# A transformer block on one core: early weight split, block-ordered q and k, paired value stages and a new timetable

## The chip, the core and the metric

The kernel runs on one core of a Trainium2 chip, in one launch. The metric is the device time of the launch in microseconds (us). Three executions of the kernel before took 483.09, 485.37 and 486.72 us, a median of 485.37 us.

## The reference

The input x has 16 sequences ("batches" below) of 256 tokens and 128 channels, in float32. Each batch has its own shift, scale and gate, made from a condition vector c. The core of it:

```python
h = _layernorm(x) * (1 + ca) + sa
x = x + ga * attention(h)          # 16 heads of 8 channels, rope on q and k, causal softmax, then Wo
h = _layernorm(x) * (1 + cb) + sb
x = x + gb * ffn(h)
```

Rope turns pairs of neighbouring channels of q and k by an angle that grows with the token's place. The feed-forward part routes all 4096 tokens together: softmax over 8 experts, the best two kept, each expert's tokens counted in order and those past a capacity dropped. Each token passes its experts and two shared ones: `silu(x @ gate) * (x @ up) @ down`.

## The kernel before

**Tiling.** Attention runs batch by batch (b from 0 to 15), feed-forward in 8 groups of two batches (i from 0 to 7, 512 tokens). There are 16 heads, in four blocks a of four heads g. A float32 product that needs more accuracy than one pass of the float32r type is made of three: the high part of each factor, and the two products of a high with a low part. The low part is the value less its high part.

**Stages of one batch.** Each is a function that one engine calls; the name in the timetable is in brackets.

- DVE and POOL make the statistics of the rows of x (`stats`, `rstd`, `norm`), PE transposes them (`x_turn`), ACT scales and shifts (`h1`) and copies the high part (`h1_high`), DVE makes the low part (`h1_low`, L831).
- PE projects q and k (`qk.0`, `qk.1`) and v (`v`). DVE multiplies by the rope table (`rope.0`, `rope.1`, L842), POOL adds the two halves (`add`), ACT and POOL split the sum into `hilo` (`hi`, `lo`).
- SP writes `hilo` to a tensor in HBM, `qk_rows` (`put`), and reads it back into `q_all` and `k_apart` in another layout: each head's 8 rows of k stand apart on their own partitions, three times (high, low, high), with zeros elsewhere (`get_q`, `get_k`, L364 to L385), and `k_late` for the second half of the tokens (`get_late`). Batch 0's q and some of its k are read by ACT's queue (`get_first`).
- PE makes all scores once for their row maxima, in 12 rounds (`max.0` to `max.11`): a matmul that writes the causal mask and one of scores, in two banks in turn; DVE reduces each (`dmax.r`, `row_max`, L852) and negates them (`neg`). PE transposes the maxima (`m_turn`), ACT copies them (`m_copy`), SP writes them into eight rows of `q_all` (`m_put`).
- PE makes the scores again, transposed, with the maxima subtracted, in 12 rounds (`exp.0` to `exp.11`) in two other banks; ACT takes the exponential into `probs` (`aexp`), POOL clears the part above the diagonal (`mask.0` to `mask.5`, L530). The last four rounds need `q_late`, which ACT and POOL make (`late_act`, `late_pool`).
- PE multiplies by v, in five stages (`values.0` to `values.4`, L1133): one for each head g of the first tokens, one for all late rows. Each waits for its mask. Then `o_copy`, `o_turn`, `onorm`, `on_turn`, `on_copy`, `wo`, `gated` and `x1` bring the result back to x.

**Feed-forward.** The gate and up weights `wgu` (2560 columns) have to be split into `wgu_hi` and `wgu_lo`. In the kernel before this is done in five parts of 512 columns through one tile, `h2T`: ACT's queue loads a part (`w_load`, L696), ACT copies the high part (`w_high`), POOL subtracts (`w_low`, L543), and then the next part is loaded. The timetable has these among batches 1 to 9. Per group: `stats2`, `rstd2`, `norm2`, `x2_turn`, `h2`, `logits`, `route.0` to `.2`, `rexp` on POOL (a power, L553), `counts`, `comb_turn`, ten experts (`gu`, `silu`, `hid`, `weigh`, `down`), `y_turn`, `final`, `store`.

**What sets the order.** The code that runs before the timetable stands in each engine's block. Everything else is called by `run` (L116) in the order of a table of numbers: each stage has a time, to which a period for each batch (16.0) or group (23.6) is added, and each engine's calls are sorted by the sum. The numbers set the order alone. The engine then runs its stages strictly in that order, each behind its own semaphore waits:

```python
    for plan, period, count in ((ONCE, 0.0, 1), (ATTENTION, ATTENTION_PERIOD, B), (FEED, FEED_PERIOD, G)):
        for entry in filter(None, plan.get(engine, "").split(",")):
            stage, time = entry.split()
            due += [(float(time) + period * n, stage, n) for n in range(count)]
```

`keep_busy` (L1065) issues matmuls whose result is not used: 12 ahead of batch 0's first `max` round, one ahead of each other round of batch 0, five ahead of batch 1's first, and 13 among the `exp` rounds of batch 15.

`k_apart` (three buffers) is cleared by ACT (`clear_k`, L592); the eight rows with ones that pick the maxima are made by POOL (`ones_rows`, L497) and copied in by SP's queue (`put_ones`, L342), which `exp.0` of the first three batches waits for. `gate_sizes` (L837) is ten small operations on DVE.

## Time and profile before

| | |
|---|---|
| three executions | 483.09, 485.37, 486.72 us |
| the profiled execution | 483.38 us |
| its span, first to last instruction | 481.6 us |
| mean granted clock of TensorE | 0.998 |
| PE busy | 454.9 us, 94% |
| POOL busy | 353.3 us, 73% |
| DVE busy | 343.1 us, 71% |
| ACT busy | 259.5 us, 54% |

The engines are PE (TensorE), DVE (VectorE), ACT (ScalarE), POOL (GpSimd) and SP (SyncE, which here only issues DMAs). A busy PE is not a PE at its peak, since matmuls overlap. A row of a timeline gives the start in us from the start of the span, the duration, the engine, the line and the operation, and in brackets how long the engine was idle before and who ended that. The chain that ended last is followed back from the last instruction; its rows have a start, a length and the instruction that the time is put down to. Groups put together all instructions of a line and shape.

### The profile page before, as it was taken

To read this page: it belongs to the slowest core of one execution; us is meant where nothing else is said; L and a number is where in the kernel's file an instruction comes from. 1 tells how busy PE (TensorE), PEld (TensorE's weight loads), DVE (VectorE), ACT (ScalarE), POOL (GpSimd) and SP (SyncE) were. 2 spreads that over 40 slices of the span, in tenths; PEclk is the share of its full clock that TensorE was granted. 3 is DMA by queue.
4 is the path that set the end of the run, shared out by engine and by line. 5 is a ranking of instruction groups with operands and counts; after the bars stand their busy time and mean duration, and the time that the engine had idled before them with its cause. 6 is when DMAs were issued, how large, how long until landed. Compare 5 with 4: busy or idle time off the path is not lost.

```text
span 481.6 us, 9195 instructions
## 1 busy us (share of the span) xinstructions
PE 454.9 (94%) x3028; PEld 313.8 (65%) x3058; DVE 343.1 (71%) x805; ACT 259.5 (54%) x489; POOL 353.3 (73%) x393
## 2 busy tenths in 40 slices
PE   3498999999999999999999899999999999999996
PEld 3454677666776677766667577666666666666673
DVE  4668988889988988888878646556565656565432
ACT  7452777776777777777777653323333232323231
POOL 4742888887988778887678988686868686868353
PEclk9999999999999999999999999999999999999999
DMA  6568334333533323433330040405050505050501
GB/s 196 160 148 207 92 122 125 106 109 96 149 121 106 114 78 124 125 104 102 93 99 19 5 176 0 176 1 197 0 200 0 199 1 199 1 197 1 197 1 44
DMA packets 37111, 50.45 MB, mean 105 GB/s; under 512 B 5192, under 2 KB 29800, under 8 KB 36040
## 3 DMA queue, kind: packets, MB, share of 16 engines
q1 hardware_dynamic: 35608, 47.37, 31.1%
q10 hardware_dynamic: 1456, 2.49, 1.8%
q8 instruction: 24, 0.39, 0.3%
q14 instruction: 23, 0.19, 0.1%
HBM read 38.30 MB, written 10.63 MB: 102 GB/s over the span
## 4 chain that ended last, share of the span: by engine, by line
PE 86%; DVE 6%; POOL 2%; DMA 2%; SPq 2%; issue 2%; ACT 1%; ACTq 0%; DVEq 0%
PE ps_b L1234 14%; PE ps_o L1145 10%; PE ps_s L1091 10%; PE ps_s L1038 8%; PE ps_s L1040 8%; PE ps_s L1039 8%; PE ps_s L1125 5%; PE ps_s L1089 5%; PE ps_s L1129 3%; DVE mx L857 2%; PE ps_t L1158 1%; PE ps_t L1173 1%; PE ps_t L1102 1%; PE ps_a L1189 1%; POOL ex L557 1%
## 5 line engine op out<-in xcount | busy, mean ns | idle before, releaser
L857 DVE TENSOR_REDUCE mx<-ps_s 128x2 f32<-128x512 f32 (+1 forms) x192 | 125.9, 683 | 25.7 <-PE ps_s L1091 23.8
L668 ACT ACTIVATE probs<-ps_s 128x512 f32<-128x512 f32 x192 | 108.5, 594 | 43.6 <-PE ps_s L1125 25.8
L576 POOL TENSOR_TENSOR v_ones<-v_ones,k_apart 128x512 f32<-128x512 f32 x64 | 84.6, 1326 | 46.6 <-DVE v_ones L993 45.9
L735 ACT ACTIVATE turned<-ps_s 128x512 f32<-128x512 f32 x80 | 47.9, 599 | 103.7 <-PE ps_s L1040 103.6
L993 DVE TENSOR_TENSOR v_ones<-turned,ps_s 128x512 f32<-128x512 f32 x80 | 54.7, 683 | 63.6 <-PE ps_s L1040 47.3
L1091 PE MATMUL ps_s<-k_apart,q_all 96*128 96x512 f32 x192 | 95.3, 515 | 0.9 <-DVE mx L857 0.5
L534 POOL TENSOR_SCALAR_AFFINE_SELECT probs<-probs 128x512 f32<-128x512 f32 (+1 forms) x96 | 75.4, 797 | 25.6 <-ACT probs L668 24.9
L1234 PE MATMUL ps_b<-v_ones,wd_sb 128*128 128x512 f32 x160 | 76.5, 592 | 0.0
L487 POOL TENSOR_SCALAR q_late<-q_all,own 104x512 fp32r<-104x512 f32 x32 | 50.5, 1589 | 4.8 <-DMA q_all<-mT 4.8
L1145 PE MATMUL ps_o<-probs,v_ones 128*32 128x128 f32 (+1 forms) x1024 | 51.6, 330 | 1.4 <-POOL probs L534 1.4
L1089 PE MATMUL ps_s<-mask_q,ident_b 128*128 128x256 bf16 (+1 forms) x162 | 49.3, 304 | 1.4 <-DVE mx L857 0.6
L1125 PE MATMUL ps_s<-q_all,k_apart 104*128 104x256 f32 x256 | 48.2, 291 | 1.0 <-DMA q_all<-mT 0.8
L557 POOL TENSOR_TENSOR ex<-euler,ldif 128x32 f32<-128x32 f32 x8 | 43.5, 5439 | 7.2 <-DVE ldif L921 7.2
L1125 PEld LDWEIGHTS ps_s<-q_all,k_apart 104*128 104x128 f32 x256 | 40.7, 190 | 4.7 <-DMA q_all<-mT 1.5
L1089 PEld LDWEIGHTS ps_s<-mask_q,ident_b 128*128 128x128 bf16 x192 | 18.6, 97 | 38.3 <-DVE mx L857 18.9
L1234 PEld LDWEIGHTS ps_b<-v_ones,wd_sb 128*128 128x128 f32 x160 | 29.1, 189 | 18.3 <-issue 14.8
L1038 PE MATMUL ps_s<-gates_mid,wgu_hi 128*128 128x512 f32 x80 | 39.5, 494 | 0.0
L1091 PEld LDWEIGHTS ps_s<-k_apart,q_all 96*128 96x128 f32 x192 | 38.3, 200 | 1.0
L1145 PEld LDWEIGHTS ps_o<-probs,v_ones 128*32 128x32 f32 x1024 | 26.4, 109 | 18.7 <-issue 8.9
L1038 PE MATMUL ps_s<-hilo,wgu_hi 128*128 128x512 f32 x80 | 38.4, 480 | 0.0
L1040 PE MATMUL ps_s<-hilo,wgu_lo 128*128 128x512 f32 x80 | 31.6, 395 | 0.0
L1040 PE MATMUL ps_s<-gates_mid,wgu_lo 128*128 128x512 f32 x80 | 31.6, 395 | 0.0
(171 smaller groups left out, 847.0 us busy)
## 6 DMA issues: line engine op xcount, KB each, us to landing
k_apart<-comb_rows SPq DMA_DIRECT2D x8, 2048.0 KB, 7.3
qk_rows<-hilo SPq DMA_DIRECT2D x32, 256.0 KB, 2.3
k_apart<-qk_rows SPq DMA_DIRECT2D x188, 32.0 KB
q_all<-qk_rows SPq DMA_DIRECT2D x45, 128.0 KB, 2.8
k_late<-qk_rows SPq DMA_DIRECT2D x48, 64.0 KB, 2.1
...
q_all<-mT SPq DMA_DIRECT2D x64, 8.0 KB
```

Of the source, the lines that this page charges most:

```text
L534: g.affine_select(out=v, in_=v, compare_op=ALU.is_ge, fill=0.0, base=0, pattern=[[0, NA if u < NG else 2 * NA], [1, P]], channel_multiplie ...
L576: g.tensor_tensor(h, h, w.rearrange("i (t e p) -> i e t p", t=T, e=E)[:, k - NSH], ALU.mult).then_inc(hid_weighed, 1)
L668: s.activation(probs[u][:, 512 * half:512 * half + 512], ps_s[2 + r % 2][:, :], ACT.Exp, scale=SCALE).then_inc(exp_done, 1)
L857: v.reduce_max(mx[:, 1 if heads == 2 else 0, NG * a + head:NG * a + head + heads], ps_s[r % 2][:, :].rearrange("p (g q) -> p g q", g=heads ...
L993: v.tensor_tensor(hid[(NX * i + k) % NH], silu[k % 2], ps_s[2 * (k % 2) + 1][:, :], ALU.mult).then_inc(hid_ready, 1)
L1038: mm(dst, w_hi, x_hi, start=True, stop=False)
L1040: return mm(dst, w_lo, x_hi, start=False, stop=True)
L1089: mm(view[:, :, keys - P:keys], ident_b[:, :], mask_q[:, 0:heads, :], start=True, stop=False, skip_group_check=True)
L1091: mm(view[:, :, :], q_all[b % NQ][0:KS, a, P * t:P * t + P], k_apart[b % NQ][0:KS, a, head:head + heads, 0:keys], start=False, stop=True, ...
L1125: ins = mm(bank[:, S * m:S * m + S], k_apart[b % NQ][0:KM, a, g, 0:P], q_all[b % NQ][0:KM, a, :], start=m == 0, stop=m == 1, skip_group_ch ...
L1145: ins = mm(ps_o[W * a:W * a + W, row:row + w], v_ones[b % NV][:, t, NG * a + g, :], probs[NG + a // 2 if t else u][:, at:at + w], start=u ...
L1234: mm(ps_b[:, :], wd_sb[:, k * D:k * D + D], hid[(NX * i + k) % NH], start=k == 0, stop=k == NX - 1, skip_group_check=True).then_inc(down_d ...
```

## The change

- **Weights.** All of `wgu` is loaded by SP's queue ahead of the timetable, into `probs` 0 to 2, which are not in use before batch 0's exponentials. `w_high` and `w_low` work from there and stand in the first batches' part of the timetable. `aexp` of batch 0 waits for `w_low`. `h2` and `norm2` of group 0 no longer wait for it.
- **x.** The first four batches are loaded as before, the others by one DMA each (`load_x`), in the timetable.
- **Layout of q and k.** The columns of the q and k weights are taken in an order in which the four blocks a of one row stand side by side. `qk_rows` then has the rows of a head's four blocks one after the other, and `k_apart` has g ahead of a, so a read of k moves 8 rows of 4 KB each, where it moved 8 times 4 rows of 1 KB. The number of DMAs is the same. `put` writes runs of 1 KB where it wrote 2 KB.
- **Ones.** `ones_rows` is done ahead of the timetable, in the tile from which `clear_k` copies, so `put_ones` goes.
- **Values.** Three stages take the place of five: two heads, two heads, the late rows. `aexp` waits for the stage that read its buffer.
- **Timetable.** New numbers, and `SHIFTS` adds an offset for the first and last batches and groups.

The core of the diff; a line of the table stands for the whole:

```diff
-NP = 5
+NP = NU // 2
...
-        exp.10 61.11, exp.11 63.13, values.2 64.71, values.3 64.72, values.4 66.30, o_turn 70.12,
+    ("pe", "weigh"): """
...
+        exp.7 50.50, exp.8 51.37, exp.9 51.78, values.0 53.22, exp.10 53.64, exp.11 54.29, values.1 58.93,
+        values.2 59.54""",
...
+                due += [(float(time) + period * n + SHIFTS.get((engine, part), {}).get(n, 0.0), stage, n)
+                        for n in range(count)]
...
+        def k_slot(b, slot, g):
+
+            at = W * slot + DK * g
+            return k_apart[b % NQ][at:at + DK, g, :, :].bitcast(F32), rows_of(b, slot % 2, 1)[DK * g:DK * g + DK]
...
-            sp.dma_start(x_all[:, 4 * NT:, :], tiles[:, 4 * NT:, :]).then_inc(x_rest, 16)
+            for n in range(0, PARTS, 2):
+                cols = slice(n * N, min(n + 2, PARTS) * N)
+                sp.dma_start(probs[n // 2][:, 0:cols.stop - cols.start], wgu[:, cols]).then_inc(w_loaded[n // 2], 16)
...
-            def put_ones(_, n):
-                sp.wait_ge(ones_made, 1)
-                sp.wait_ge(k_clear[n], 1)
-                sp.dma_start(k_apart[n][KS:KM, :, :, :].rearrange("r a g q -> r a (g q)").bitcast(F32),
-                             max_ones.unsqueeze(1).to_broadcast([2 * NG, NA, NG * S])).then_inc(ones_put[n], 16)
...
-                    sp.dma_start(qk_rows[b, :, 2 * s:2 * s + 2, :], hilo[:, s, :, :].bitcast(F32)).then_inc(stored, 16)
+                    sp.dma_start(qk_rows[b, s].rearrange("j p q -> p j q"), hilo[:, s, :, :].bitcast(F32)
+                                 ).then_inc(stored, 16)
...
+            ones_rows()
+            pool.wait_ge(ones_made, 1)
             rstd_of(0)
...
-            clear_k(0, 0)
+            clear_v(0, 0)
+            clear_v(0, 1)
             act.wait_ge(qkv_loaded, 16 * 2)
...
                 if b > 0 and half == 0:
-                    act.wait_ge(pv_done, NP * (b - 1) + min(u, NP - 1) + 1)
+                    act.wait_ge(pv_done, NP * (b - 1) + u // 2 + 1)
+                elif half == 0 and u < NU // 2:
+                    act.wait_ge(w_lo_done, min(2 * u + 2, PARTS))
...
             def w_high(_, part):
-                act.wait_ge(w_loaded, 16 * (part + 1))
-                s.activation(wgu_hi[:, columns(part)], h2T, ACT.Copy).then_inc(w_hi_done, 1)
+                act.wait_ge(w_loaded[part // 2], 16)
+                s.activation(wgu_hi[:, columns(part)], raw_part(part), ACT.Copy).then_inc(w_hi_done, 1)
...
-            def values(b, u):
-                pe.wait_ge(exp_masked, NU * b + (u + 1 if u < NG else NU))
+            def values(b, n):
+                pe.wait_ge(exp_masked, NU * b + 2 * n + 2)
```

**Where instructions move.** The first place is the start on DVE, from the low parts of the q and k weights to batch 0's rope. Before (the lines are those of the kernel before):

```order
L827 TENSOR_TENSOR wqk_lo<-wturn_sb,wqk_hi 128x256
L764 BN_STATS st1<-x_all 128x6 x2
L767 BN_AGGR mv1<-st1 128x2 x2
L835 TENSOR_TENSOR h1_lo<-h1T,h1_hi 128x256
L849 TENSOR_TENSOR turned<-ps_b,rope_tab 128x512
L849 TENSOR_TENSOR turned<-ps_a,rope_tab 128x512
L772 TENSOR_SCALAR xn1<-x_all,mv1,rstd1 128x128 x2
L791 TENSOR_SCALAR gates_ends<-gates_ends 16x128
```

After, the ten operations of `gate_sizes` (the `gates_ends` and `gb` rows, of which the last six are shown) stand ahead of the statistics of batch 1 and of batch 0's low part `h1_lo`:

```order
L892 SCALAR_TENSOR_TENSOR gates_ends<-gates_ends 16x128
L888 TENSOR_SCALAR gb_sign<-gb_raw 128x16
L889 TENSOR_SCALAR gb_neg<-gb_raw 128x16
L890 TENSOR_TENSOR gb_raw<-gb_neg,gb_raw 128x16
L891 TENSOR_SCALAR gb_raw<-gb_raw 128x16
L892 SCALAR_TENSOR_TENSOR gb<-gb_sign,gb_raw 128x16
L858 BN_STATS st1<-x_all 128x6 x2
L861 BN_AGGR mv1<-st1 128x2 x2
L935 TENSOR_TENSOR h1_lo<-h1T,h1_hi 128x256
L866 TENSOR_SCALAR xn1<-x_all,mv1,rstd1 128x128 x2
L949 TENSOR_TENSOR turned<-ps_b,rope_tab 128x512
L949 TENSOR_TENSOR turned<-ps_a,rope_tab 128x512
```

In both, `h1_lo` is what batch 0's q and k projections wait for; it moved behind `gate_sizes`.

The second place is the start on ACT, up to the second batch's `h1T`. Before:

```order
L593 ACTIVATE k_apart0<-probs4 128x4096
L602 ACTIVATE wqk_hi<-wqkv_sb 128x256
L604 ACTIVATE wqk_hi<-wturn_sb 128x256
L597 ACTIVATE v_ones0<-probs4 128x1024
L607 ACTIVATE h1T<-ps_a,mod 128x256
L623 ACTIVATE h1_hi<-h1T 128x256
L694 DMA wd_sb<-in_wd 128x1280
L593 ACTIVATE k_apart1<-probs4 128x4096
L640 ACTIVATE hilo<-qk 128x512
L633 ACTIVATE v_ones0<-ps_b 128x16x8 x2
L607 ACTIVATE h1T<-ps_a,mod 128x256
```

After:

```order
L697 ACTIVATE v_ones1<-probs4 128x1024
L703 ACTIVATE wqk_hi<-wqkv_sb 128x256
L706 ACTIVATE wqk_hi<-wturn_sb 128x256
L693 ACTIVATE k_apart2<-probs5 128x4096
L709 ACTIVATE h1T<-ps_a,mod 128x256
L725 ACTIVATE h1_hi<-h1T 128x256
L693 ACTIVATE k_apart0<-probs5 128x4096
L742 ACTIVATE hilo<-qk 128x512
L801 ACTIVATE wgu_hi<-probs0 128x512 x2
L801 ACTIVATE wgu_hi<-probs1 128x512
L735 ACTIVATE v_ones0<-ps_b 128x16x8 x2
L709 ACTIVATE h1T<-ps_a,mod 128x256
```

The copy that clears a `k_apart` buffer (4096 columns) stood behind batch 0's `h1T` and now one stands ahead of it; three parts of `w_high` (the `wgu_hi` rows) stand between batch 0's `hilo` and batch 1's `h1T`.

The third place is PE in the middle of attention, the turn from one batch to the next around the second and third value stages (`ps_o` rows; `ps_s0` and `ps_s1` are `max` rounds, `ps_s2` and `ps_s3` are `exp` rounds). Before, the late rows' stage, `probs4` and `probs5`, stands between rounds:

```order
L1089 MATMUL ps_s1<-mask_q,ident_b 128x512
L1091 MATMUL ps_s1<-k_apart2,q_all2 128x512
L1145 MATMUL ps_o<-probs2,v_ones2 32x256 x4
L1145 MATMUL ps_o<-probs3,v_ones2 32x256 x4
L1089 MATMUL ps_s0<-mask_q,ident_b 128x2x128
L1091 MATMUL ps_s0<-k_apart2,q_all2 128x512
L1125 MATMUL ps_s2<-q_all1,k_apart1 128x256 x2
L1125 MATMUL ps_s3<-q_all1,k_apart1 128x256 x2
L1145 MATMUL ps_o<-probs4,v_ones2 32x128 x2
L1145 MATMUL ps_o<-probs5,v_ones2 32x128 x2
L1145 MATMUL ps_o<-probs4,v_ones2 32x128 x2
L1145 MATMUL ps_o<-probs5,v_ones2 32x128 x2
```

After, the second pair and the late rows follow each other, behind the next batch's first two `max` rounds:

```order
L1187 MATMUL ps_s0<-mask_q,ident_b 128x2x128
L1189 MATMUL ps_s0<-k_apart2,q_all2 128x512
L1187 MATMUL ps_s1<-mask_q,ident_b 128x2x128
L1189 MATMUL ps_s1<-k_apart2,q_all2 128x512
L1246 MATMUL ps_o<-probs2,v_ones2 32x256 x4
L1246 MATMUL ps_o<-probs3,v_ones2 32x256 x4
L1246 MATMUL ps_o<-probs4,v_ones2 32x128 x2
L1246 MATMUL ps_o<-probs5,v_ones2 32x128 x2
L1246 MATMUL ps_o<-probs4,v_ones2 32x128 x2
L1246 MATMUL ps_o<-probs5,v_ones2 32x128 x2
```

Between the batch's last `exp` round and the stage of its late rows, which needs the last mask, there were three `max` rounds, `x_turn`, two value stages of one head and two `exp` rounds of the next batch; now there are `qk.0` and `qk.1` of a later batch, two `max` rounds and one value stage of two heads.

## Rows read from the trace of the kernel before

**Rows 1.** Busy time by stretch: us, then each engine's busy us (instructions), clock, DMA share, GB/s

```profile
75.00:100.00 25.00, 24.96 (x241) 18.50 (x242) 22.14 (x46) 18.61 (x37) 20.99 (x24) 1.00 0.41 122
...
250.00:275.00 25.00, 22.67 (x223) 15.07 (x218) 18.78 (x55) 18.11 (x35) 23.31 (x23) 1.00 0.04 12
...
300.00:325.00 25.00, 25.00 (x102) 17.02 (x101) 15.02 (x45) 8.04 (x15) 18.61 (x17) 1.00 0.23 86
```

**Rows 2.** Timeline of PE, first 66 us: start, us, line, operation, [idle before it, releaser]

```profile
12.50 0.58 PE L1038 MATMUL ps_b<-h_hi,wqk_hi 128*128 128x256 f32 x1 [2.63 <-DVE h_lo L835]
...
23.00 0.58 PE L1038 MATMUL ps_b<-h_hi,wqk_hi 128*128 128x256 f32 x1 [4.21 <-DVE h_lo L835]
...
26.57 3.84 PE L1068 MATMUL ps_o<-ident_b 128*128 128x512 bf16 x12
30.64 0.27 PE L1089 MATMUL ps_s<-mask_q,ident_b 128*128 128x256 bf16 x1 [0.23 <-issue]
...
55.53 0.39 PE L1102 MATMUL ps_t<-ident,neg_mx 128*32 128x128 f32 x2 [0.48 <-DMA k_apart<-qk_rows]
...
62.54 1.08 PE L1145 MATMUL ps_o<-probs,v_ones 128*32 128x128 f32 x32
```

**Rows 3.** Timeline of ACT, first 66 us

```profile
10.15 3.62 ACT L593 ACTIVATE k_apart<-probs 128x4096 fp32r<-128x4096 f32 x1
```

**Rows 4.** Timeline of DVE, first 66 us

```profile
17.96 0.21 DVE L791 TENSOR_SCALAR gates_ends<-gates_ends 16x128 f32<-16x128 f32 x1
...
18.45 1.39 DVE L793 TENSOR_TENSOR gates_ends<-gates_ends 16x128 f32<-16x128 f32 x1
...
21.34 0.18 DVE L793 TENSOR_TENSOR gb_raw<-gb_neg,gb_raw 128x16 f32<-128x16 f32 x1
...
21.76 0.17 DVE L795 SCALAR_TENSOR_TENSOR gb<-gb_sign,gb_raw 128x16 f32<-128x16 f32 x1
```

**Rows 5.** Timeline of POOL, first 66 us

```profile
15.42 1.05 POOL L503 TENSOR_SCALAR_AFFINE_SELECT probs<-probs 8x1024 f32<-8x1024 f32 x1
...
18.44 1.26 POOL L527 TENSOR_TENSOR hilo<-qk,hilo 128x512 fp32r<-128x512 f32 x1 [0.74 <-ACT hilo L640]
```

**Rows 6.** Chain that ended last, whole span: start us, us, what

```profile
101.45 1.00 PE ps_o L1145 x16
...
117.18 1.00 PE ps_o L1145 x16
...
132.48 1.00 PE ps_o L1145 x16
...
206.81 1.00 PE ps_o L1145 x16
...
221.61 1.00 PE ps_o L1145 x16
```

**Rows 7.** The same chain, 206 to 222 us

```profile
213.38 0.21 PE ps_s L1089
...
221.25 0.13 PE ps_s L1089
```

**Rows 8.** Groups by line and shape: count, busy us, mean ns, idle before

```profile
L668 ACT ACTIVATE probs<-ps_s 128x512 f32<-128x512 f32 x192 | 108.5, 594 | 43.6 <-PE ps_s L1125 25.8 <-PE ps_s L1129 15.3
...
L487 POOL TENSOR_SCALAR q_late<-q_all,own 104x512 fp32r<-104x512 f32 x32 | 50.5, 1589 | 4.8 <-DMA q_all<-mT 4.8
...
L557 POOL TENSOR_TENSOR ex<-euler,ldif 128x32 f32<-128x32 f32 x8 | 43.5, 5439 | 7.2 <-DVE ldif L921 7.2
...
L534 POOL TENSOR_SCALAR_AFFINE_SELECT probs<-probs 128x1024 f32<-128x1024 f32 x32 | 34.9, 1093 | 22.1 <-ACT probs L668 21.9
...
L764 DVE BATCH_NORM_STATS2 st<-x_all 128x6 f32<-128x128 f32 x64 | 14.6, 280 | 0.0
...
L849 DVE TENSOR_TENSOR turned<-ps_b,rope_tab 128x512 f32<-128x512 f32 x16 | 11.1, 691 | 3.8 <-PE ps_b L1040 3.5
...
L545 POOL TENSOR_TENSOR wgu_lo<-wmod_sb,wgu_hi 128x512 fp32r<-128x512 f32 x5 | 6.4, 1287 | 1.0 <-ACT wgu_hi L705 1.0
```

336 lines of the change are left out of this document (209 added, 127 removed), and 3 rows, old and new, of the table SHIFTS.

## The prediction

> **What bounds the kernel now.** I read the stretches first. From 75 us on PE is busy 24.96 of 25.00 us, and in feed-forward 25.00 of 25.00 [rows 1]. The change removes no matmul and shortens none: the three value stages hold the matmuls of the five. So in these stretches a new order can only give back what is hidden inside "busy", and the places to look at are those where PE does wait. The timeline of PE at the start is the first: 2.63 us before batch 0's projections and 4.21 us before batch 1's, both for the low part that DVE makes, and the first `max` round starts at 30.64 us [rows 2]. The chain that ended last is the second. A batch of attention is the distance between two equal value stages: 221.61 - 206.81 = 14.80 us late in attention, but 117.18 - 101.45 = 15.73 and 132.48 - 117.18 = 15.30 us where the weight parts stand [rows 6]. The third is the turn into feed-forward: PE busy 22.67 of 25.00 us from 250 to 275 [rows 1].
>
> **The start, step by step.** Three things are put in front of batch 0's projections.
> POOL: the ones (three operations, of which the last took 1.05 us [rows 5], so about 3.1 us) now stand ahead of batch 0's `rstd`. They begin while `rstd` waits for the statistics anyhow; by my estimate `rstd` is late by some 1.2 us, and that ends beside the modulation matmuls, so it costs nothing. Without that cover it would cost the 1.2.
> ACT: a clear of 3.62 us [rows 3] now stands ahead of `h1` of batch 0 and makes it later by most of that.
> DVE: `gate_sizes` ran from 17.96 to 21.93 us [rows 4], 3.97 us, and now stands ahead of batch 0's `h1_low`. Its one slow operation is 1.39 us long where the same line took 0.18 us on another tile [rows 4]; without that delay the ten would take about 2.7 us. That covers most of the clear's delay on ACT: batch 0's projections move from 12.50 us [rows 2] to about 15.1 us, later by 2.6 us (by 4 with the slow operation).
> Batch 1's projections stood behind `gate_sizes` at 23.00 us. They now stand behind three `w_high` copies on ACT, each about as long as an exponential of the same 512 columns, 0.59 us [rows 8], so 1.8 us: I come to 24.3 us. The 12 filling matmuls, 3.84 us, follow batch 1's v as before, and the first `max` round goes from 30.64 [rows 2] to about 31.9 us, later by 1.3. The loads of q and k for it land sooner than that.
> What is gained comes behind it. From the first `max` round to batch 1's turned maxima took 55.53 - 30.64 = 24.89 us [rows 2], and DVE is what holds it. In the new order DVE does two batches' statistics and batch 3's rope elsewhere: 4 x 0.28 + 2 x 0.69 = 2.5 us [rows 8], and I add 0.9 for `h1_low` and the small operations. So it is reached at 31.9 + 24.9 - 3.4 = 53.4 us, earlier by 2.1. By then PE has done batch 0's first value stage but not batch 3's projections, about even. The start gives 2.0 us. Ends: the delays of 2.6 and 1.3 stay and nothing is made good, +4; or as much again is gained as PE waits before the two projections now, 2.63 + 4.21, -7.
>
> **Weight parts.** In batches 4 to 9 the load, `w_high` and `w_low` go. The two long periods show 0.93 + 0.50 = 1.4 us over 14.80 [rows 6]. They go: -1.4. Their work at the start is five `w_low` of 1.29 us on POOL [rows 8] beside its idle time there, and five copies on ACT, counted above as far as they stand in front of something. Ends: 0 (the long periods had another cause) to -2.
>
> **A steady batch.** The mask matmul behind a value stage took 0.21 us, one that follows a score round 0.13 [rows 7]. Three value stages in a batch are now two places instead of three, one of them ahead of an `exp` round. I take twice 0.08, about 0.15 us a batch, for 11 batches: -1.6. DVE's and ACT's work is the same, in another order. Ends: every 0.5 us that the new order packs better or worse is 5.5 us, so -5.5 to +5.5.
>
> **The turn into feed-forward.** `rexp` takes 5.44 us on POOL [rows 8]. Before, it stood between masks of batch 14, and PE waited for these; now it stands ahead of batch 14's `late_pool`, which its ninth `exp` round waits for. From the last mask of batch 13 POOL has 5.4 and two `late_pool` of 1.6 to do [rows 8], 8.6 us, and `x1` and `cum` besides, while PE has by my count some 7 to 9 us of work up to that round. So PE waits 1 to 3 us in another place, for the waits that it loses. The 13 filling matmuls stay. I take -0.5, from -2.3 (all of the idle time goes [rows 1]) to +3.
>
> **At nothing.** The new layout of `qk_rows`: the number of DMAs is the same, so SP's queue is as long, and in these rows PE waits for a load of k once, 0.48 us [rows 2]. What hides the loads is a whole period between `put` and the first `max` round of that batch; if they came 3 us later, the first round would wait. x in pieces: one DMA of SP's queue a batch, four batches ahead of use. `put_ones` goes from SP's queue, ahead of nothing that waits. Feed-forward has new places for `down` in pairs; each still has the mask multiply of its expert behind it by more than one expert, and PE has no idle time there to lose: 0, from -1 to +2.
>
> **The sum.** -2.0 - 1.4 - 1.6 - 0.5 = -5.5 us on the profiled execution's 483.38 us: 477.9. The median of the three runs is 485.37, 2.0 us above that execution, so 479.8 us is what I expect of a median, 1.1% faster. About 1% is what a measurement of this kernel tells from no change.
>
> **A rule that speaks against it.** `gate_sizes`' 16x128 multiply took 1.39 us from 18.45 to 19.84 us, and POOL's subtraction of two tiles ran from 18.44 to 19.70 [rows 4, 5]: DVE ended right after POOL. The Trainium skill, SBUF — State Buffer, section "Who interferes with whom", says that VectorE and GpSimd share a port pair as an exclusive lock, and that a VectorE instruction with two SBUF inputs waits out a GpSimd one that reads SBUF; the trace agrees, 1.39 against 0.18 us. By that rule alone the sum would be that of the second rival.
>
> **The rivals.**
> *The start gives nothing* (time 482): the first `max` round is 1.3 us late, and PE's owed projections eat the rest. The sum is then -3.5. For it: PE fills every gap it is given from 62 us on. Against: DVE's work in that stretch does shrink.
> *POOL holds up DVE at the start* (time 486): five `w_low` of 1.29 us [rows 8] now stand among batches 0 to 2, where DVE makes the two low parts that PE waits for. Where each holds up one of these to its end, that is up to 6.4 us on the path: 479.8 + 6.4 = 486.2, no change. For it: the 1.39 us row. Against: only two or three of the five have a DVE operation of that kind beside them.
> *The late values wait in every batch* (slower, 492): between the last `exp` round and the late value stage PE now has two projections, two `max` rounds and one value stage of 1.00 us [rows 6], by my estimate 3.2 us. In that time ACT must take two exponentials (2 x 0.59) with a small copy ahead, and POOL clear a double mask (1.09) [rows 8]: 2.3 us and the copy, one behind the other, some 2.7. The margin is 0.5 us. From there on each us that ACT comes late is a us of PE: with 1.4 us of backlog it is 0.9 us in 14 batches, 12.6 us, so 492. For it: ACT now does `v_copy` and `m_copy` right there. Against: ACT is busy only 18.6 of 25 us [rows 1].
> *Everything packs* (time 470): the start gives 7, a batch 0.5: -7 - 1.4 - 5.5 = -13.9, so 471.5, and 470 with the turn. For it: the offsets for the first and last batches are made for just these places. Against: PE shows no idle time in a steady batch.
>
> **How the numbers follow.** The forecast, 474 to 484 by its own terms, has 0.43 (0.33 of it below 480.5, 1% under the median), "everything packs" 0.17, "the start gives nothing" 0.17, POOL's hold 0.11, the late values 0.12. Faster by over 1%: 0.33 + 0.17 = 0.50. Slower by over 1%: 0.12 and 0.02 of POOL's hold, 0.14. Within 1%: the rest, 0.36. The range is 470 to 489: it leaves out the worst of the late values and the best of the packing.
>
> **What would show it.** Right: batch 0's projections near 15 us and batch 1's near 24, the first `max` round near 32, batch 1's turned maxima near 53.5; periods of 14.6 to 14.7 us from batch 4 on, with none above 15; one wait of PE for `late_pool` or a mask near batch 14. Wrong: a wait of PE for a mask in every batch (the late values), a first `max` round after 35 us, DVE operations of over 1 us beside `w_low`, or periods below 14.4 us.

## The result: 0.6% slower, and the profile after

Twenty executions of the changed kernel have a median of 487.76 us, twenty of the kernel before 484.41 us. The ratio is 1.0064, with an interval of 1.0046 to 1.0082: slower by 0.6%, where 1.1% faster was forecast. The profiled execution has a span of 484.0 us (before 481.6), 2.4 us more, where the medians differ by 3.4.

The stretches of the kernel after; the last three answer to [rows 1], the first is the start (us, busy us and instructions of PE, weight loads, DVE, ACT, POOL, then clock, DMA share, GB/s):

```profile
25.00:37.50 12.50, 9.32 (x39) 5.77 (x40) 5.79 (x13) 7.40 (x8) 7.15 (x15) 0.88 1.02 245
75.00:100.00 25.00, 23.43 (x218) 17.42 (x220) 22.18 (x44) 14.94 (x32) 19.81 (x33) 1.00 0.35 105
250.00:275.00 25.00, 21.82 (x215) 13.74 (x217) 18.83 (x52) 15.96 (x31) 21.29 (x21) 1.00 0.15 53
300.00:325.00 25.00, 25.00 (x103) 17.16 (x102) 13.62 (x46) 8.41 (x16) 19.17 (x19) 1.00 0.21 86
```

From 25 to 37.5 us the DMA engines are busy all the time (share 1.02), PE is busy 9.32 of 12.50 us and its granted clock is 0.88. From 75 to 100 us PE is busy 23.43 us, where it was 24.96 [rows 1]; from 250 to 275 us 21.82 where it was 22.67; feed-forward is full in both.

PE's timeline at the start, answering to [rows 2]:

```profile
14.72 0.58 PE L1136 MATMUL ps_b<-h_hi,wqk_hi 128*128 128x256 f32 x1 [5.01 <-DVE h_lo L935]
...
24.52 0.58 PE L1136 MATMUL ps_b<-h_hi,wqk_hi 128*128 128x256 f32 x1 [5.33 <-DVE h_lo L935]
...
27.91 2.75 PE L1166 MATMUL ps_o<-ident_b 128*128 128x512 bf16 x12
33.84 0.28 PE L1187 MATMUL ps_s<-mask_q,ident_b 128*128 128x256 bf16 x1 [3.18 <-DMA q_all<-qk_rows]
...
57.31 0.39 PE L1200 MATMUL ps_t<-ident,neg_mx 128*32 128x128 f32 x2
```

The projections come where they were forecast (15.1 and 24.3). The first `max` round does not: the filling matmuls end at 30.66 us, and then PE waits 3.18 us for q. The chain that ended last says how long that load was on its way, 8 us:

```profile
25.78 8.02 DMA q_all<-qk_rows
```

The queues of ACT and SP at that time (start, length of the issue, what is loaded):

```profile
22.77 0.38 ACTq L797 DMA_DIRECT2D wd_sb<-in_wd  x1
23.19 0.97 ACTq L748 DMA_DIRECT2D q_all<-qk_rows  x2
...
27.37 0.59 SPq L448 DMA_DIRECT2D gates_ends<-gate_rows  x1
28.00 0.52 SPq L448 DMA_DIRECT2D gates_mid<-gate_rows  x1
28.57 1.01 SPq L448 DMA_DIRECT2D gates_ends<-gate_rows  x1
...
30.24 1.71 SPq L454 DMA_DIRECT2D qk_rows<-hilo  x2
38.20 0.80 SPq L464 DMA_DIRECT2D q_all<-qk_rows  x2
```

`load_down` (640 KB) is issued right ahead of batch 0's q, and `load_gates` (three broadcasts, 1 MB) 2.9 us ahead of batch 1's `put`. That `put` is issued at 30.24 us, and `get_q`, which waits until it has landed, follows at 38.20.

DVE and POOL at the start, answering to [rows 4, 5]:

```profile
14.28 0.39 DVE L935 TENSOR_TENSOR h_lo<-h1T,h_hi 128x256 fp32r<-128x256 f32 x1
...
23.21 1.25 DVE L935 TENSOR_TENSOR h_lo<-h1T,h_hi 128x256 fp32r<-128x256 f32 x1 [4.83 <-ACT h_hi L725]
```

```profile
21.70 2.48 POOL L643 TENSOR_TENSOR wgu_lo<-probs,wgu_hi 128x512 fp32r<-128x512 f32 x2
```

Two equal value stages late in attention on the chain, answering to [rows 6]; four batches lie between them:

```profile
162.53 1.00 PE ps_o L1246 x16
...
219.81 1.00 PE ps_o L1246 x16
```

(219.81 - 162.53) / 4 = 14.32 us a batch, where it was 14.80. The groups, answering to [rows 8], have the durations of before:

```profile
L594 POOL TENSOR_SCALAR q_late<-q_all,own 104x512 fp32r<-104x512 f32 x32 | 49.9, 1569 | 0.1
L655 POOL TENSOR_TENSOR ex<-euler,ldif 128x32 f32<-128x32 f32 x8 | 43.6, 5446 | 5.5 <-DVE ldif L1019 5.4
```

**The lag.** To see where time goes when the order differs, I count PE's work: each instruction with the median time that its kind takes in the kernel before, overlap with its neighbour left out (the mask matmuls don't count, since some of their records are missing), and ask how much later a kernel reaches the same sum; each figure is a mean over 15 us. The columns are times in the kernel before. The lags are read from one profiled execution of each kernel; a ratio is taken to executions of the kernel before made beside that run, whose medians were 483.6 to 484.8 us; e2, e4 and i2 were executed four times, the others ten times or more. All kernels that were run:

| kernel | median, us | ratio (interval) | 45 | 60 | 105 | 150 | 240 | 285 |
|---|---|---|---|---|---|---|---|---|
| after | 487.8 | 1.0064 (1.0046-1.0082) | 4.5 | 3.8 | 6.3 | 4.2 | 1.8 | 2.4 |
| e1 wd early | 485.6 | 1.0026 (0.9999-1.0053) | 1.6 | 2.9 | 5.5 | 3.2 | 2.2 | 2.9 |
| e2 gate rows early | 488.8 | 1.0094 (1.0061-1.0126) | 4.9 | 4.5 | 7.4 | 6.8 | 5.1 | 6.9 |
| e3 both early | 483.6 | 0.9996 (0.9974-1.0018) | 0.7 | 0.0 | 2.7 | 0.7 | -0.8 | -0.1 |
| e4 `gate_sizes` late | 490.2 | 1.0120 (1.0087-1.0152) | 3.5 | 4.8 | 7.4 | 5.2 | 4.1 | 4.7 |
| f1 = e3, start order | 483.0 | 0.9953 (0.9926-0.9981) | -1.1 | -1.7 | 0.9 | -0.9 | -1.2 | -0.6 |
| f2 = f1, weights behind | 481.9 | 0.9952 (0.9927-0.9976) | -1.0 | -1.6 | 1.0 | 1.9 | -0.5 | 0.1 |
| f3 = e3, five value stages | 483.4 | 0.9991 (0.9965-1.0017) | 0.2 | -0.5 | 2.0 | 0.1 | -1.2 | -0.4 |
| f4 = e3, old layout | 482.3 | 0.9956 (0.9930-0.9981) | 0.4 | -0.3 | 2.2 | -0.3 | -0.7 | -0.3 |
| g1 = f1, SP order | 483.5 | 0.9985 (0.9950-1.0020) | -1.0 | -1.6 | 2.0 | -0.6 | -2.6 | -2.0 |
| g2 = f2, SP order | 481.7 | 0.9946 (0.9919-0.9974) | -1.5 | -2.2 | 1.8 | -0.8 | -3.6 | -3.1 |
| g3 = before, early weights | 487.8 | 1.0064 (1.0041-1.0087) | 5.1 | 4.6 | 4.7 | 3.3 | 3.4 | 3.4 |
| g4 = f1, half maxima | 483.9 | 0.9977 (0.9951-1.0004) | -0.1 | -0.3 | 2.1 | 1.5 | 0.4 | 1.0 |
| h1 = g2, one late load back | 480.6 | 0.9939 (0.9915-0.9962) | -0.4 | -1.0 | 3.2 | 0.8 | -1.2 | -0.7 |
| h2 = h1, `rstd` ahead | 481.7 | 0.9947 (0.9924-0.9971) | -1.5 | -2.3 | 1.6 | -0.3 | -1.1 | -0.5 |
| h3 = g3, weights elsewhere | 482.6 | 0.9965 (0.9937-0.9993) | -0.6 | -1.1 | -1.0 | -2.5 | -2.5 | -1.4 |
| i1 = before, wd late | 487.3 | 1.0063 (1.0034-1.0093) | 4.2 | 3.4 | 3.3 | 3.2 | 3.3 | 3.3 |
| i2 = before, both late | 490.4 | 1.0140 (1.0087-1.0193) | 5.4 | 6.6 | 6.5 | 6.5 | 6.5 | 6.5 |

The changed kernel loses 3.8 us up to 60 us, 2.5 more up to 105, gains 4.5 back up to 240, loses 0.6 in the turn, and keeps 2.4 through feed-forward: the difference of the two spans.

How this is split depends on the weights where the order of work differs. With each instruction's whole duration as its weight, the columns 60 to 240 of the kernels with the new timetable are 1.5 to 2.4 us lower (after: 1.5, 4.8, 2.7, -0.2), while 45 and 285 and all columns of the kernels with the old one stay within 0.3. So between two timetables the split is an estimate, to some 2 us; between kernels with the same one it hardly changes. PE's idle time points the same way: from 60 to 105 us it is 2.38 us, where it was 0.05, and from 240 to 292 us 3.27, where it was 2.33.

### The profile page after: what moved, and what is told of

Its sections match the earlier page's. It is cut to its first block, busy times and chain, and to the rows that moved or that the text cites. A ratio compares the mean times of both kernels' runs of the same rounds, so it can differ in the third digit from the quotient of the medians.

```text
span 484.0 us, 9206 instructions
## 1 busy us (share of the span) xinstructions
PE 452.6 (94%) x3039; PEld 319.3 (66%) x3058; DVE 339.1 (70%) x806; ACT 255.9 (53%) x489; POOL 352.6 (73%) x393
## 4 chain that ended last, share of the span: by engine, by line
PE 80%; DVE 5%; DMA 5%; SPq 4%; issue 2%; ACT 2%; ACTq 1%; POOL 1%; DVEq 0%
PE ps_b L1335 14%; PE ps_s L1189 8%; PE ps_s L1136 8%; PE ps_s L1138 8%; PE ps_s L1137 8%; PE ps_o L1246 7%; PE ps_s L1226 6%; PE ps_s L1187 5%; PE ps_s L1230 3%; DMA q_all<-qk_rows 3%; DVE mx L957 2%; SPq L485 2%; PE ps_a L1290 1%; DMA qk_rows<-hilo 1%; PE ps_b L1159 1%
## 5 line engine op out<-in xcount | busy, mean ns | idle before, releaser
L957 DVE TENSOR_REDUCE mx<-ps_s 128x2 f32<-128x512 f32 (+1 forms) x192 | 127.6, 687 | 23.0 <-PE ps_s L1189 18.2
L771 ACT ACTIVATE probs<-ps_s 128x512 f32<-128x512 f32 x192 | 109.6, 595 | 19.9 <-PE ps_s L1226 10.2
L674 POOL TENSOR_TENSOR v_ones<-v_ones,k_apart 128x512 f32<-128x512 f32 x64 | 82.9, 1313 | 47.7 <-DVE v_ones L1091 36.1
L1189 PE MATMUL ps_s<-k_apart,q_all 96*128 96x512 f32 x192 | 97.1, 520 | 0.5 <-DVE mx L957 0.5
L1187 PE MATMUL ps_s<-mask_q,ident_b 128*128 128x256 bf16 (+1 forms) x173 | 53.7, 311 | 5.1 <-DMA q_all<-qk_rows 3.9
L1226 PE MATMUL ps_s<-q_all,k_apart 104*128 104x256 f32 x256 | 52.6, 297 | 0.6 <-DMA q_all<-mT 0.5
L1246 PE MATMUL ps_o<-probs,v_ones 128*32 128x128 f32 (+1 forms) x1024 | 48.9, 329 | 0.2 <-POOL probs L632 0.2
L1226 PEld LDWEIGHTS ps_s<-q_all,k_apart 104*128 104x128 f32 x256 | 42.6, 190 | 7.7 <-ACT probs L771 2.0
L1246 PEld LDWEIGHTS ps_o<-probs,v_ones 128*32 128x32 f32 x1024 | 27.7, 109 | 16.6 <-issue 4.8
L1136 PE MATMUL ps_s<-hilo,wgu_hi 128*128 128x512 f32 x80 | 38.2, 478 | 0.0
L1137 PE MATMUL ps_s<-hilo,wgu_hi 128*128 128x512 f32 x80 | 31.6, 395 | 0.0
```

What stands on the lines that cost most here:

```text
L674: g.tensor_tensor(h, h, w.rearrange("i (t e p) -> i e t p", t=T, e=E)[:, k - NSH], ALU.mult).then_inc(hid_weighed, 1)
L771: s.activation(probs[u][:, 512 * half:512 * half + 512], ps_s[2 + r % 2][:, :], ACT.Exp, scale=SCALE).then_inc(exp_done, 1)
L957: v.reduce_max(mx[:, 1 if heads == 2 else 0, NG * a + head:NG * a + head + heads], ps_s[r % 2][:, :].rearrange("p (g q) -> p g q", g=heads ...
L1136: mm(dst, w_hi, x_hi, start=True, stop=False)
L1137: mm(dst, w_hi, x_lo, start=False, stop=False)
L1187: mm(view[:, :, keys - P:keys], ident_b[:, :], mask_q[:, 0:heads, :], start=True, stop=False, skip_group_check=True)
```

## The experiments

### e1 to e4: what makes the start late

The theory was the two transfers; the rival, the order of stages on DVE and ACT. e1 and e2 move one load each, e3 both:

```diff
-        load_down -30.39, get_first -26.40,
+        load_down -53.00, get_first -26.40,
-        put_gates -68.19, load_gates -16.69
+        put_gates -68.19, load_gates -67.50
```

> The changed kernel with one thing moved: load_down (640 KB of wd) on ACT's queue stands right behind batch 0's h1_high, as before the change, and no longer just ahead of get_first. Theory (transfers): in the changed kernel wd and the gate rows (1 MB) share the DMA engines with batch 0's q and k and batch 1's put from 23 to 38 us, and the first max round waits 3.2 us for q. Then this run has batch 0's q in about 2.5 us sooner, the first max round at about 31.5 us instead of 33.8, and a time some 1.5 us below the changed kernel's 487.8. Rival (order on DVE and ACT makes the start late): first max no more than 0.5 us sooner, time within 0.5 us of the changed kernel.

> The changed kernel with one thing moved: load_gates (three broadcasts of the gate rows, 1 MB) on SP's queue stands right behind put_gates, in SP's idle time between 13 and 20 us, and no longer behind get_late of batch 0. Theory (transfers): batch 1's put, issued at 30.2 us, no longer lands 8 us later but after about 3, so that batch 1's loads are issued near 33 us instead of 38.2 and its first max round comes 2 to 4 us sooner than 47.5; batch 0's q some 1 us sooner; time 1 to 2 us below the changed kernel's 487.8. Rival (order on DVE and ACT): time within 0.5 us of the changed kernel.

> Both moves of the two runs before it: wd and the gate rows are loaded between 13 and 20 us. Theory (transfers): the DMA share from 25 to 37.5 us falls from 1.02 to about 0.6, the first max round comes right behind the filling matmuls at about 31.3 us, TensorE's granted clock in that stretch is back at 1.00, and the lag behind the kernel before at equal PE work falls from 4.3 us to 1.5 to 2; time 484 to 485.5, no slower than the kernel before. Rival (order on DVE and ACT): first max no sooner than 33 us, time within 0.5 us of the changed kernel's 487.8.

e3, PE and SP:

```profile
31.42 0.27 PE L1187 MATMUL ps_s<-mask_q,ident_b 128*128 128x256 bf16 x1
```

```profile
16.38 0.33 SPq L448 DMA_DIRECT2D gates_ends<-gate_rows  x1
...
17.23 0.43 SPq L448 DMA_DIRECT2D gates_ends<-gate_rows  x1
...
30.25 1.71 SPq L454 DMA_DIRECT2D qk_rows<-hilo  x2
32.40 0.80 SPq L464 DMA_DIRECT2D q_all<-qk_rows  x2
```

```profile
25.00:37.50 12.50, 12.49 (x56) 7.54 (x56) 8.94 (x18) 7.88 (x10) 7.16 (x15) 0.82 0.53 144
```

With both loads issued between 12 and 18 us, `put` of batch 1 is issued at the same time (30.25) but `get_q` follows at 32.40 instead of 38.20, the first `max` round stands right behind the filling matmuls at 31.42, the DMA share halves, and the lag at 60 us falls from 3.8 to 0.0. The time falls by 0.68% (0.9996 against 1.0064), 3.3 us, to that of the kernel before. Two things of what was expected did not come as expected: the granted clock of the whole stretch is 0.82 and not 1.00 (behind the first `max` round it is 1.00; see the last section), and the moves don't add up. wd alone (e1) takes 2.9 us off at 45 us, but batch 1's loads stay late and 2.9 of lag stand at 60 us; by the ratios its time is 1.8 us lower. The gate rows alone (e2) give nothing, since the first round then still waits 2.99 us for q behind wd. The chain of e2 has that load:

```profile
26.13 7.94 DMA q_all<-qk_rows
```

So wd by itself makes batch 0's q late, by as much as both did (8.02). Batch 1's `put` is held up by either: from its issue to `get_q` it is 7.96 us in the changed kernel, 4.90 in e1, 5.39 in e2 and 2.15 in e3. A stall of batch 1 hides what is given back in batch 0, and the other way round.

e4 puts `gate_sizes` back behind batch 0's rope and `put_gates` behind its `get_late`:

```diff
-        gate_sizes -23.33
+        gate_sizes 4.80
-        put_gates -68.19, load_gates -16.69
+        put_gates -20.00, load_gates -16.69
```

> The changed kernel with gate_sizes put back behind batch 0's rope on DVE, and put_gates behind batch 0's get_late on SP. Theory (transfers): batch 0's projections start at about 13 us instead of 14.7, its put 1.5 us sooner, but q still waits for wd on the same queue and the gate rows come later still; the first max round moves by 0 to 1 us, time within 1 us of the changed kernel's 487.8. Rival (order on DVE): all that follows is 1.5 to 2 us sooner, first max near 32, time near 486.

```profile
33.58 0.98 SPq L454 DMA_DIRECT2D qk_rows<-hilo  x2
39.50 0.83 SPq L464 DMA_DIRECT2D q_all<-qk_rows  x2
```

```profile
46.86 0.39 PE L1187 MATMUL ps_s<-mask_q,ident_b 128*128 128x256 bf16 x1 [3.44 <-DMA q_all<-qk_rows]
```

The projections start at 13.10 us and the first `max` round near 31 us, 2.8 sooner, more than either theory had it; but the gate rows are now broadcast from 31.75 us, `put` of batch 1 waits behind them, PE waits 3.44 us for batch 1's q, and the time is the worst of the four. A start 2.8 us sooner was worth nothing while the loads of the next batch were late.

### i1 and i2: the same fault put into the kernel before

If the transfers are the whole cause, the kernel before has to lose the same, with its own order on DVE and ACT.

```diff
-        clear_v.0 -30.31, load_down 4.61,
+        clear_v.0 -30.31, load_down 26.01,
-        put_gates 3.43, load_gates 19.33,
+        put_gates 3.43, load_gates 3.44,
```

> The kernel before with load_down (640 KB) on ACT's queue just ahead of get_first, where the changed kernel has it. Theory (transfers): batch 0's q lands 2 to 3 us later, the first max round at 31.5 to 33.5 us instead of 30.6, and little of it is made good: time 0.5 to 2.5 us above the kernel before, ratio 1.001 to 1.005. Rival (the order on DVE and ACT is what lost the time): first max within 0.5 us, ratio 1.000.

> The same, and load_gates (1 MB) right behind put_gates on SP, ahead of batch 1's put, as in the changed kernel. Theory (transfers): batch 1's put lands 5 us later and its loads are issued near 38 us instead of 32.6, lag at 45 to 60 us 3 to 5 us, ratio 1.006 to 1.010. Rival: as before, lag at 60 us under 1 us, ratio 1.000 to 1.002.

i1's first `max` round ("issue" says that the profile shows nothing that PE waited for), and the transfer in the chain ahead of it, `put`, which batch 0's last loads of q and k wait for:

```profile
33.67 0.27 PE L1089 MATMUL ps_s<-mask_q,ident_b 128*128 128x256 bf16 x1 [3.50 <-issue]
```

```profile
19.79 7.92 DMA qk_rows<-hilo
```

The first `max` round moves from 30.64 [rows 2] to 33.67 us, by 3.0, and the lag stays at 3.2 to 3.3 us from 105 us on (1.0063); with both loads 6.5 us (1.0140), more than expected. Here the wd load stood on ACT's queue, and what took 7.92 us was SP's `put`; the median landing of a `put` in the first 60 us of the kernel before is 3.1 us. The transfers are shown as the cause of the late start, on both kernels.

### f1 and f2: does the order at the start matter then?

f1 is e3 with `clear_k.2` behind batch 0's `h1_high` and `clear_k.0`, and `gate_sizes` right behind batch 0's `h1_low`; f2 also moves three `w_high` and two `w_low` behind batch 1:

```diff
-        clear_k.2 -70.48,
+        clear_k.2 -45.70,
-        gate_sizes -23.33
+        gate_sizes 0.70
...
-        w_high.0 -39.21, w_high.1 -37.87, w_high.2 -35.99,
+        w_high.0 -26.30, w_high.1 -26.20, w_high.2 -26.10,
-        w_low.0 3.63, w_low.1 9.49,
+        w_low.0 17.40, w_low.1 17.50,
```

> The kernel with wd and the gate rows early (the third run), and two stages of the start moved off the path to batch 0's projections: clear_k.2 on ACT stands behind batch 0's h1_high and clear_k.0, and gate_sizes on DVE right behind batch 0's h1_low. Theory (what the prediction charged to the start is real, and every us of the first max round stays to the end): projections of batch 0 at 12.2 us instead of 14.7, the first max round near 29 us instead of 31.4, time 2 to 2.5 us below the third run's 483.6, so about 481.3. Rival (DVE's row maxima or the loads of q and k bound the first three batches): the first max round comes sooner but batch 1's turned maxima stay within 0.7 us of 53.5, time within 0.7 us of 483.6.

> The run before it, and w_high of parts 0 to 2 behind batch 1's h1_high and get_first on ACT, w_low of parts 0 and 1 behind batch 1's lo on POOL. Theory (the copies and POOL's hold are on the path): batch 1's h1_low no longer 1.25 us long beside a w_low but 0.42, its projections 2 us sooner than in the run before, the first max round 1.5 to 2 us sooner (then it may wait for q), time 1 to 2 us less. Rival (the loads of q bound it): the first max round at most 0.5 us sooner, time within 0.5 us of the run before.

f1's projections start at 12.52 us, its first `max` round at 29.5, and the lag at 60 us is 1.7 lower than e3's. Of that 0.5 us is left at 285 us in the profile; the medians differ by 0.7 us, the ratios by 0.43% (2.1 us), with intervals that overlap. In f2 batch 1's low part takes 0.42 us instead of 1.25:

```profile
20.83 0.42 DVE L935 TENSOR_TENSOR h_lo<-h1T,h_hi 128x256 fp32r<-128x256 f32 x1 [3.29 <-ACT h_hi L725]
```

but the first `max` round then waits 1.99 us for q and comes no sooner than f1's (29.66): the rival. So what the prediction charged to the start's order is real, about 2 us at 60 us. In these two profiles more than half of it is lost again by 285 us; how much of it a median keeps is not resolved. Where: in f1 in three waits for q (2.4 us in all), in f2 in one of 2.2 us near 131 us. The chain of f2 there, SP's queue and then the load:

```profile
125.35 0.42 SPq L464
...
130.42 0.30 SPq L479
130.76 2.28 DMA q_all<-qk_rows
```

### g1 and g2: SP's queue as a loop

In the new timetable SP issues `m_put`, `load_x`, `get_late`, `put`, then waits for the `put` to land, then `get_q` and `get_k`; before, `put` came right behind `m_put`. One batch of g1, where `get_late` and `load_x` are put back behind `get_k`:

```profile
174.32 3.22 SPq L488 DMA_DIRECT2D q_all<-mT  x4
178.34 1.75 SPq L457 DMA_DIRECT2D qk_rows<-hilo  x2
180.54 0.79 SPq L467 DMA_DIRECT2D q_all<-qk_rows  x2
181.43 2.63 SPq L477 DMA_DIRECT2D k_apart<-qk_rows  x8
184.10 1.33 SPq L482 DMA_DIRECT2D k_apart<-qk_rows  x4
185.48 0.31 SPq L483 DMA_DIRECT2D q_all<-qk_rows  x1
185.92 1.90 SPq L499 DMA_DIRECT2D k_late<-qk_rows  x3
188.55 3.23 SPq L488 DMA_DIRECT2D q_all<-mT  x4
```

Issuing alone is 11.9 us of a batch of 14.23 (188.55 - 174.32), and the landing of the `put` is waited for within it: SP has little room.

```diff
-        load_x 0.00, put 21.05, get_q 21.87, get_k 25.24, get_late 34.51""",
+        put 21.05, get_q 21.87, get_k 25.24""",
+    ("sp", "late"): """
+        load_x -6.70, get_late 25.30""",
```

> The run with the start reordered (f1), and on SP's queue get_late and load_x of a batch right behind its get_k, from batch 3 on, so that put follows m_put at once, as in the kernel before. Theory (SP's queue is a loop: m_put, load_x, get_late, put, its landing, get_q, get_k, the max rounds, and m_put again two batches later; 2.4 us of it less): the waits of PE for q in batches 5 to 9 (2.4 us in three) go to below 0.7, no batch takes longer than 14.6 us from there to batch 12, the lead of 1 us at batch 2 is kept to the turn, time 1 to 1.5 us below f1's, near 481.5. Rival (these waits are chance of single landings): waits and time within 0.7 us of f1.

> The same order of SP's queue on the run with w_high and w_low behind batch 1 (f2). Theory (SP's loop): the one wait of 2.2 us for q near 131 us goes, time 1.5 to 2 us below f2's profile of 481.7 us span, so a span near 480, ratio to the kernel before 0.991 to 0.993. Rival (chance): as f2.

In both profiles the theory holds from 105 us on: the lag falls by 4.6 and 5.4 us up to 240, where it fell by 2.1 and 1.5 in f1 and f2, and PE no longer waits for these loads of q there. Before 105 us about 1 us more is lost. The spans are 479.6 and 478.5 us. The medians do not follow: 483.5 and 481.7, no better than f1 and f2, and g1's ten executions spread from 481.0 to 487.4. So the mechanism is seen in two profiles, and a gain from it is not shown.

### g3 and h3: early weights alone, in the kernel before

`wgu` goes into `probs` 0 to 2 at the start, `w_high` and `w_low` into batches 0 to 2; the rest as before. The two differ in where POOL subtracts:

```diff
-        w_low.0 42.30, w_low.1 42.40, w_low.2 42.50, w_low.3 58.30, w_low.4 58.40
+        w_low.0 48.10, w_low.1 48.20, w_low.2 58.30, w_low.3 58.40, w_low.4 58.50
```

> The kernel before with one part of the change: wgu loaded by SP into probs 0 to 2 at the start, w_high and w_low of all five parts in batches 0 and 1 behind get_first and h1_high on ACT and behind lo on POOL, timetable as before in all else. Prediction's term: the periods of 15.8 and 15.3 us of batches 4 and 5 become 14.8, 1.4 us less, and the start costs nothing: 483.0. Rival (the weight parts had hidden gaps in five batches, as the lag of the changed kernel between 120 and 240 us suggests): 2 to 3 us less. Rival (POOL's subtractions hold up DVE at the start): no gain.

> The kernel before with the early weights as in the run g3, but the five subtractions on POOL behind rstd of batch 3 (two) and behind lo of batch 2 (three), where POOL was idle, so that v_copy of batch 1 no longer waits for its ones. Theory (the prediction's term: 1.4 us, start costs nothing): first maxima turned at 41.6 us as before, lag 0 to 105 us, -1.3 to -1.4 us from 150 us on, time 483.0, ratio 0.997. Rival (the copies on ACT or the DMA of 1.3 MB cost the start in any place): lag at 60 us over 1 us, ratio 1.000 or more.

In g3 three subtractions stand ahead of the ones of `v_ones` on POOL, and ACT's copy of batch 1's v waits for these:

```profile
29.95 3.74 POOL L548 TENSOR_TENSOR wgu_lo<-probs,wgu_hi 128x512 fp32r<-128x512 f32 x3
```

```profile
34.48 0.45 ACT L636 ACTIVATE v_ones<-ps_b 128x128 f32<-128x128 f32 x2 [4.88 <-POOL v_ones L498]
```

Those 3.7 us on an engine with idle time all around cost 5.1 us at 45 us (the copy holds up batch 2's `h1`, and PE waits 3.52 us for its low part). From 105 to 150 us the lag falls by 1.4, and it stays there. h3, with the subtractions behind the ones, has as much (from -1.0 to -2.5) without the loss, and 0.9965; of that, 1.1 us goes again in the turn, where the granted clock is 0.57 from 266 to 270 us. Early weights by themselves give what the prediction put on them, and the start bears them if nothing waits behind them.

### f3 and f4: pairing and layout undone

```diff
-NP = NU // 2
+NP = NU - 1
-values.0 53.22, exp.10 53.64, exp.11 54.29, values.1 58.93, values.2 59.54
+values.0 53.22, values.1 53.23, exp.10 53.64, exp.11 54.29, values.2 58.93, values.3 58.94, values.4 59.54
```

> The third run with the value stages undone: five again (one head each, the late rows), at the same places in the order, values.1 right behind values.0 and values.3 right behind values.2, and an exponential waits for the one stage that read its buffer. Theory (the pairing only saves waits, the order of the rest makes the shorter period): the same order of matmuls, period 14.3 to 14.4 us as before, time within 0.7 us of 483.6. Rival (the pairing makes the 0.45 us a batch): periods of 14.6 to 14.8, time 487 to 489.

```diff
-    qk_rows = nc.dram_tensor("qk_rows", [B, 2, 2, P, S], F32, kind="Internal").ap()
+    qk_rows = nc.dram_tensor("qk_rows", [B, P, 4, S], F32, kind="Internal").ap()
-        k_apart = [sb(f"k_apart{n}", [P, NG, NA, S], F32R) for n in range(NQ)]
+        k_apart = [sb(f"k_apart{n}", [P, NA, NG, S], F32R) for n in range(NQ)]
...
```

> The third run with the layout undone: columns of the q and k weights, qk_rows, k_apart and its copies as in the kernel before (k read as 8 times 4 rows of 1 KB, put in runs of 2 KB). Theory (layout costs and gives nothing, as the prediction had it): time within 0.7 us of 483.6. Rival (4 KB rows make the loads of k land sooner): the loads of k land 1 us later or more, PE waits for them in the first batches, time 1 to 5 us above 483.6.

Five stages at the same two places take the same time (0.9991 against 0.9996, lags within 0.8 us everywhere): the shorter period comes from the order, not from there being three stages. The old layout has a span of 481.4 us against 481.5, and a ratio of 0.9956 against 0.9996 with intervals that overlap: the new layout gives nothing that could be measured, and whether it costs something is not resolved.

### g4, h1, h2: the loss between 60 and 105 us

All kernels with the new timetable lose 2.4 to 4.2 us there. In the changed kernel PE's waits in this stretch are nearly all for DVE: 0.9 us for a low part and 1.0 for row maxima. The chains of f1 and e3 go through DVE's row maxima of batch 3, which stand behind `norm` of batch 5 and so behind POOL's `rstd`. g4 leaves out half of the columns of DVE's row maxima of batches 2 and 3, which makes these reduces shorter:

```diff
-    ps_s[r % 2][:, :].rearrange("p (g q) -> p g q", g=heads), AX_X)
+    ps_s[r % 2][:, :].rearrange("p (g q) -> p g q", g=heads)[:, :, 0:w], AX_X)
```

> The f1 kernel where DVE takes the row maxima of batches 2 and 3 over half of the columns only (this leaves out half of that work), so that DVE's 24 reduces there are about 0.25 us shorter each. Theory (the second loss, 2 us at equal PE work between 60 and 105 us, is DVE's preparation of batches 4 and 5 that the start put off, and DVE is the bound there): PE busy 75 to 90 us rises from about 13.5 to over 14.5, the lag at 105 us is 1.5 to 2.5 us lower, time 1 to 2 us below f1's. Rival (the wait for rstd behind the masks on POOL, or ACT, is the bound): lag at 105 us lower by less than 0.7 us, time within 0.7 us of f1's.

f1, then g4, 75 to 90 us:

```profile
75.00:90.00 15.00, 13.96 (x131) 9.78 (x131) 13.68 (x27) 9.16 (x21) 12.45 (x14) 1.00 0.36 109
```

```profile
75.00:90.00 15.00, 13.62 (x113) 9.73 (x116) 11.23 (x27) 9.55 (x21) 12.36 (x14) 1.00 0.38 113
```

DVE is busy 11.23 us instead of 13.68, PE no more than before (13.62 against 13.96), and 2.4 us are lost from 60 to 105 us, as in f1 (2.6). DVE's reduces are not the only bound: the theory falls. The chain of g4 goes through the put of batch 2's maxima instead. h1 puts that put ahead of batch 3's `get_late`, h2 also `rstd` of batch 5 ahead of the last mask of batch 1:

```diff
-    ("sp", "late"): {0: -80.66, 1: -17.04, 2: 13.88, 3: 1.60, ...
+    ("sp", "late"): {0: -80.66, 1: -17.04, 2: 13.88, 3: 10.70, ...
...
+    ("pool", "power"): {0: -25.2, 1: -23.41, 2: -20.74, 3: -17.75, 5: -5.0, ...
```

> The run with SP's order and the weights behind batch 1 (g2), but batch 3's get_late again behind m_put of batch 2, so that batch 2's maxima are put about 2.6 us sooner than there. Theory (the put of the maxima bounds batch 2): the lag at 105 us falls from 1.8 to about 0.9 us, that at 240 us stays under -3.6, span 477.5 to 478.5, ratio to the kernel before 0.990 to 0.994. Rival (DVE's norm of batch 5, which waits for rstd behind the masks of batch 1, bounds it as much): lag at 105 us within 0.4 us of g2's 1.8.

> The run before it (h1) with rstd of batch 5 on POOL ahead of the last mask of batch 1. Theory (DVE's row maxima of batch 3 stand behind norm of batch 5, and that behind rstd): the row maxima of batch 3 start 0.7 to 1.1 us sooner, lag at 105 us 0.5 to 1 us below h1's, span the same amount less. Rival (the put of the maxima or the late values of batch 1, whose mask is now later, bound it): no change, or up to 0.7 us more.

Neither settles it. In h1 a load of q happened to take 4.02 us just there, and 4.2 us were lost; h2 lost 3.9. What holds PE back in batches 2 and 3 stays open: more than one chain is about as long, and the landing of single loads decides among them. h1 is the fastest of all by its median, 480.6 us, 0.6% under the kernel before and 1.2% under the changed one.

## Why the prediction was wrong, point by point

**The start: the step that failed.** The delays of the projections were right. Wrong was the sentence "The loads of q and k for it land sooner than that." I counted the instructions that the table moves and not the bytes that two of them issue: `load_down` went from 9.72 us to 22.77, just ahead of q, and `load_gates` from 38.04 to 27.37, just ahead of batch 1's `put`. 1.6 MB stood among transfers on which everything waits. "What hides the loads is a whole period between `put` and the first `max` round" was a statement on the steady state; the first two batches have no such period. Instead of the forecast -2.0 the start lost 3.8 us at 60 us; e3 takes all of it away, i1 and i2 make as much in the other kernel. The rest of the start's sum holds where the loads come in time: e3 has its first `max` round at 31.42 us (forecast 31.9) and batch 1's turned maxima at 53.54 (forecast 53.4), 22.12 us later, 2.8 under the 24.89 of before; in the changed kernel, behind the wait, it is 57.31 - 33.84 = 23.47, only 1.4 under.

```profile
53.54 0.39 PE L1200 MATMUL ps_t<-ident,neg_mx 128*32 128x128 f32 x2
```

What that is worth is less sure: at equal work e3 is level with the kernel before at 60 us (by whole durations 2.2 us ahead), so whether PE's owed work is "about even", as the sum had it, stays open.

**A term that was missing: 2.5 us between 60 and 105 us.** "In the new order DVE does two batches' statistics and batch 3's rope elsewhere" was booked as a gain at the start, and as nothing where "elsewhere" is. Batches 2 and 3 lose it in every kernel with the new table and in none with the old one. By what chain is open (g4, h1, h2).

**Weight parts: right.** -1.4 forecast; 1.4 and 1.5 between 105 and 150 us in g3 and h3. The cost at the start was nothing only where no stage waited behind the subtractions.

**A steady batch: right in sign, too small.** Forecast -0.15 us, measured 14.80 - 14.32 = 0.48 us. Over four batches of each trace, overlap left out, the `max` rounds with their masks take 4.98 us a batch, where they took 5.16: that is about the term that was forecast. Two more of its size were left out. The second pair of heads and the late rows now follow each other, so the value stages take 1.00 + 1.87 us, where they took 1.00 + 1.00 + 1.01; and the turning of the maxima takes 0.22, where it took 0.38. Before:

```profile
212.37 1.01 PE ps_o L1145 x32
...
220.52 0.38 PE ps_t L1102 x2
```

After:

```profile
163.96 0.22 PE ps_t L1200 x2
...
166.55 1.87 PE ps_o L1246 x48
```

f3, with five stages, has 1.88 us there, so it is the places that count and not the number of stages. No run brings the places back: this split is read from the traces alone.

**The turn: mis-sized.** -0.5 forecast, +0.6 by the lag (1.8 to 2.4), and PE is idle 0.9 us longer from 240 to 292 us. The wait for batch 14's `late_pool` came, 0.5 us of it, not 1 to 3.

**At nothing.** Layout: no gain, as forecast; a cost of up to 2 us is not excluded (f4). Feed-forward: right, the lag doesn't move in it. x in pieces and SP's order: not quite nothing; `load_x` and `get_late` between `m_put` and `put` tighten SP's loop (f2, g1, g2), by an amount that the medians don't resolve.

**The rivals.** POOL's hold on DVE was the nearest in time (486) and not the cause. The hold itself is there: `h1_low` of batch 1 took 1.25 us beside two `w_low`, and 0.42 in f2 without them, 0.83 us of the 6.4 that the rival had. The Trainium skill, SBUF — State Buffer, section "Who interferes with whom", has VectorE and GpSimd take turns on one port pair; the two rows agree. The late values never waited: PE's wait for a mask is 0.2 us in all. "The start gives nothing" had the right place and allowed 1.3 us for it; by the lag it is what is left once the loads are in time (e3, 0.0 at 60 us). Two of the signs that were to show the forecast wrong came, a DVE operation of 1.25 us beside `w_low` and a period of 14.32 us, and neither is what made the kernel slower.

The sum by the lag: 3.8 + 2.5 - 4.5 + 0.6 = +2.4 us, against -2.0 + 0 - 3.0 - 0.5 = -5.5.
